# VectorE's order within a step: attention and scale operations ahead of convolution taps, maxima and statistics

**Profile.** The page is one execution under the profiler, slowest core; times in us unless marked ns, Lnnn a source line. Parts: engine busy times, 40 slices in busy tenths (PEclk is TensorE's granted clock), DMA queues, the critical chain, the costliest instruction groups (busy, mean ns, idle before and its releaser), DMA issues.

```text
span 1289.5 us, 24600 instructions; the slowest of 8 cores (1276.4 to 1289.5 us)
## 1 busy us (share of the span) xinstructions
PE 1110.8 (86%) x7994; PEld 767.6 (60%) x7994; DVE 973.1 (75%) x1710; ACT 745.0 (58%) x1209; POOL 141.6 (11%) x382
## 2 busy tenths in 40 slices
PE   0136656589999999999999999999999999999987
PEld 0124545466666767676666666676767676766433
DVE  3866566787978787878878696978787877868873
ACT  1258979856564747564656556464746565544730
POOL 0001502020202020110201020202020110000000
PEclk9997889789999999999999999999999999999999
DMA  8837814501010101010111101010101000000102
GB/s 246 266 144 255 298 60 164 170 12 66 34 66 34 51 17 66 34 66 34 66 34 34 67 33 67 33 67 24 51 26 67 34 34 34 34 34 34 66 34 82
DMA packets 23453, 97.92 MB, mean 76 GB/s; under 512 B 2848, under 2 KB 5536, under 8 KB 17952
## 3 DMA queue, kind: packets, MB, share of 16 engines
q1 hardware_dynamic: 23328, 96.35, 21.8%
HBM read 79.56 MB, written 16.78 MB: 75 GB/s over the span
## 4 chain that ended last, share of the span: by engine, by line
PE 55%; DVE 21%; issue 11%; DMA 5%; ACT 5%; SPq 1%; DVEq 1%; POOL 0%; ACTq 0%; POOLq 0%
PE psE L381 12%; PE psF L381 12%; PE psA L342 11%; PE psB L342 10%; DVE sb_bst L569 3%; DMA sb_raw<-w2r 3%; DVE sb_yv L674 3%; DVE sb_h L657 2%; DMA sb_raw<-w1r 2%; PE psC L367 2%; PE psD L367 2%; DVE sb_h L725 2%; DVE sb_cols L584 2%; DVE sb_acc L690 2%; ACT sb_raw L855 1%
## 5 line engine op out<-in xcount | busy, mean ns | idle before, releaser
L381 PE MATMUL psE<-sb_w2q,sb_h 128*128 128x512 fp8e4 x1024 | 388.5, 379 | 9.6 <-ACT sb_g L969 5.9
L381 PE MATMUL psF<-sb_w2q,sb_h 128*128 128x512 fp8e4 x1024 | 388.3, 379 | 0.0
L342 PE MATMUL psB<-sb_xqT,sb_w1q 128*128 128x256 bf16 x2048 | 252.8, 278 | 19.7 <-DVE sb_w1q L547 15.8
L342 PE MATMUL psA<-sb_xqT,sb_w1q 128*128 128x256 bf16 x2048 | 253.4, 278 | 12.7 <-DVE sb_w1q L547 10.7
L342 PEld LDWEIGHTS psB<-sb_xqT,sb_w1q 128*128 128x128 fp8e4 x2048 | 203.5, 100 | 71.5 <-issue 21.9
L342 PEld LDWEIGHTS psA<-sb_xqT,sb_w1q 128*128 128x128 fp8e4 x2048 | 203.8, 100 | 64.9 <-issue 14.9
L381 PEld LDWEIGHTS psE<-sb_w2q,sb_h 128*128 128x128 f16 x1024 | 100.1, 98 | 111.9 <-issue 15.1
L725 DVE TENSOR_TENSOR sb_h<-sb_h,sb_rb 128x1024 int16<-128x1024 f16 x128 | 156.0, 1219 | 5.6 <-ACT sb_rb L855 3.5
L381 PEld LDWEIGHTS psF<-sb_w2q,sb_h 128*128 128x128 f16 x1024 | 100.2, 98 | 98.5 <-issue 0.3
L914 ACT ACTIVATE sb_h<-psC,sb_convb 128x256 f16<-128x256 f32 x144 | 60.3, 470 | 137.5 <-PE psC L367 137.1
L914 ACT ACTIVATE sb_h<-psD,sb_convb 128x256 f16<-128x256 f32 x144 | 60.3, 470 | 137.0 <-PE psD L367 136.8
(11 more groups left out here) (133 smaller groups left out, 1226.3 us busy)
## 6 DMA issues: line engine op xcount, KB each, us to landing
sb_raw<-w2r SPq DMA_DIRECT2D x26, 1024.0 KB, 6.9
sb_xin<-x SPq DMA_DIRECT2D x16, 1024.0 KB, 5.3
sb_raw<-w1r SPq DMA_DIRECT2D x16, 1024.0 KB, 16.4
sb_xres<-x SPq DMA_DIRECT2D x32, 512.0 KB, 4.1
out<-sb_g SPq DMA_DIRECT2D x32, 512.0 KB, 2.9
sb_basis_f<-basis SPq DMA_DIRECT2D x1, 512.0 KB, 8.7
sb_basisT_f<-basisT SPq DMA_DIRECT2D x1, 512.0 KB, 8.6
sb_coef_f<-qc SPq DMA_DIRECT2D x1, 128.0 KB, 3.4
```

The costliest lines, as they stand in the source:

```text
L342: mm = t.matmul(out=psAB[m % 2][:, cc * 256:(cc + 1) * 256], lhsT=w1q[:, 2 * m + cc, dk, :], rhs=xqT[p % 2][:, dk, :], start=(dk == 0), st ...
L381: mm = t.matmul(out=bank[:, 0:512], lhsT=ring[i % 3][:, c, 2 + tl * 128: 130 + tl * 128], rhs=w2q[:, c, o:o + 512], start=(c == 0), stop=( ...
```

**Old kernel.**

| what | value |
|---|---|
| time, median of 3 | 1291.84 us |
| profiled execution: time; span of the slowest core | 1291.08 us; 1289.5 us |
| busy in the span: PE, DVE (VectorE), ACT (ScalarE) | 86%, 75%, 58% |
| PE busy in 0-200, 200-300 us | 85.66 us, 72.80 us |
| PE busy in each 100 us from 300 to 1200 us | 96.49 to 98.81 us, granted clock 1.00 |
| DVE busy in each 100 us from 300 to 1200 us | 76.37 to 83.35 us |
| convolution tap on VectorE (L674, L678), mean | 478, 484 ns |
| running maximum (L690), mean | 684 ns |
| eviction of the first product (L657), mean | 687 ns |

**Reference program.**

```python
xn = _layernorm(x)
# linear attention with decay, projections factored through a basis of 128 columns
scores = (xn @ q_w) @ (xn @ k_w).T * decay_weights
s = (scores @ (xn @ v_w)) @ o_w.T * out_scale
# feed-forward, activations rounded to 8 bits by row, weights to -1, 0, 1
h = bit_linear(xn, w1)                  # 1024 -> 4096
h = depthwise_conv1d(h.transpose(0, 2, 1), conv_w, conv_b)   # 3 taps along rows
h = _silu(h.transpose(0, 2, 1))
g = _silu(bit_linear(h, w2))            # 4096 -> 1024
x = x + s * g
```

**Patch.** In the step body of VectorE, the block of small operations (`row_scale`, `mean_w`, `absmax_x`, `scale_col`, `attention_q`, `attention_mask`, `state`) now stands directly behind the eviction and the rounding, ahead of `conv_v`, `absmax_h`, `add_res`, `stats`. `quant_x` stays at the end. No operation is added, removed or resized, and no other engine's program changes. In steps 4 and 5 the order comes out as before.

```diff
                 if do_q:
                     quant_h(i_q, k_q, 1)
-                for back in (2, 1):
-                    ...
-                                conv_v(u // 16, u % 16, cc)
-                if m % 2 == 1:
-                    ...
-                        absmax_h(i, b)
-                if m in (1, 9) and 0 <= p - 3 < NG:
-                    add_res(p - 3, m // 8)
                 if m == 5 and 0 <= p - 2 < NG:
                     row_scale(p - 2)
                 if p == 1 and m == 5:
                     mean_w(1, psH, 2)
-                if has_a and m in (5, 6):
-                    stats(p + 2, m - 5)
                 if has_e:
                     if m == 1:
                         absmax_x(e, 1)
                     if m == 2:
                         absmax_x(e, 0)
                         if p >= 0:
                             scale_col(e)
-                    if m == 4:
-                        quant_x(e, 1)
-                    if m == 5:
-                        quant_x(e, 0)
                     if m == 6:
                         attention_q(e)
                     if m == 7:
                         attention_mask(e)
                     if m == 9:
                         state(e, 1)
                     if m == 11:
                         state(e, 0)
+                for back in (2, 1):
+                    ...
+                                conv_v(u // 16, u % 16, cc)
+                if m % 2 == 1:
+                    ...
+                        absmax_h(i, b)
+                if m in (1, 9) and 0 <= p - 3 < NG:
+                    add_res(p - 3, m // 8)
+                if has_a and m in (5, 6):
+                    stats(p + 2, m - 5)
+                if has_e and m == 4:
+                    quant_x(e, 1)
+                if has_e and m == 5:
+                    quant_x(e, 0)
```

More of the change, by code:

```diff
@@ L808, in vector_program @@
                     quant_h(i_q, k_q, 1)
+                if m == 5 and 0 <= p - 2 < NG:
+                    row_scale(p - 2)
+                if p == 1 and m == 5:
+                    mean_w(1, psH, 2)
+                if has_e:
+                    if m == 1:
+                        absmax_x(e, 1)
+                    if m == 2:
+                        absmax_x(e, 0)
+                        if p >= 0:
+                            scale_col(e)
+                    if m == 6:
+                        attention_q(e)
+                    if m == 7:
+                        attention_mask(e)
+                    if m == 9:
+                        state(e, 1)
+                    if m == 11:
+                        state(e, 0)
                 for back in (2, 1):
```

**Effect.** Faster: a run takes 2.3% less time than it did.

The changed kernel takes 1263.65 us (median of 4 runs, 1263.35 to 1264.15) against 1291.87 us before (1291.8 to 1292.54): 28.2 us less, ratio 0.977 with a 95% interval of 0.9755 to 0.9787. In the profiled execution the slowest core's span goes from 1289.5 to 1262.6 us.

A forecast was written before the change was run, and what follows sets the result against it. The prediction took TensorE to set the pace from 300 to 1200 us. Three waits of 20.4 us, less perhaps 2, plus 1 to 5 from the first phases, made about 21 us: 1271 us, 8 times in 10 between 1264 and 1281.

The forecast's parts named there:

- All three waits go nearly completely: TensorE's waits on VectorE for scaled queries, scale's diagonal and masked scores, once per phase each, nearly vanish: 20.4 us.
- 20.4 us: Gain from TensorE's three waits over 11 phases: 8.8 for scaled queries, 7.3 for the diagonal, 4.3 for masked scores.
- Less perhaps 2 for newly exposed waits: Deduction from the gain for small waits newly exposed once the three waits go: perhaps 2 us.
- Plus 1 to 5 us from the first phases: First phases have the same waits, but VectorE and weight loads limit, so most is taken back: 1 to 5 us gained.
- Three waits as three independent terms: Each wait judged by work its operation passes: queries' 0.8 us disappears; diagonal 0.96 against 0.7; mask 1.65 against 0.4.
- Slower through waits of the moved operations: Moved mask and state updates wait 0.8 us each on VectorE: 2.4 us a phase against 1.9 gained, about 1297 us; chance 0.04.

**Why the direction and the cause were right and the size too small.**

**The main cause.** VectorE's order made TensorE stop three times in a phase: for the scale's diagonal (`scale_col`), the scaled queries (`attention_q`) and the masked scores (`attention_mask`), which stood behind convolution taps, maxima and statistics that TensorE was not waiting for. The change put them ahead, and the stops went. From the start of phase 3 to the last first-product matmul, a stretch that is the same on every core within 0.05 us, TensorE took 889.3 us before and 862.3 after, 27.0 us less of the 28.2 in all. With these three operations alone moved it was 862.3 us too, and the kernel took 1260.4 us; with the full change in a second set, 1260.0 us; with the two state updates alone, 1291.1 us against 1290.6 us before. Without the second profile the state updates would have looked like a cost of 3 us: the first profile of the full change began phase 3 at 300.5 us on its slowest core, the second at 295.6.

**"All three waits go nearly completely": right.** The three waits, 20.4 us from 320 to 1180 us before, are absent after the change, and TensorE is busy 99.98% of the time from 400 to 1100 us.

**"20.4 us": the term that was mis-sized; the three waits were worth 27.0 us.** The forecast took for their price the idle time that the trace writes ahead of the instruction that waited. A matmul's record reaches 0.16 us past the moment at which the next could have started (0.82 us recorded for six convolution matmuls, 0.66 us from their start to the next one in an unbroken stream). At each stop this run-out counts as busy. Taken from the start of one step to the start of the next, a stop cost 0.89 us for the diagonal, 0.94 for the queries and 0.56 for the mask, where the rows call about 0.66, 0.77 and 0.39 idle. The window from 320 us also left out the first of 12 stops for the diagonal. With 11 stops for each of the others that makes 27.2 us; with all 34 recorded idle times it would be 21.1. TensorE's busy share has the same error: 97.3% of 400 to 1100 us looked like 2.7% to be had, and a usual phase became 3.4% shorter (69.17 to 66.79 us, a factor of 1.036, where the busy share rose by a factor of 1.027). The time spent in weight loads comes nearer: 68.03 us of each 100 before, 70.65 after, a factor of 1.039. The Trainium skill, "Perfetto Trace Analysis", section Identifying the Most-Contended Engine, says that matmul busy time is not a good measure of how close TensorE is to its limit, and names weight-load busy time as a better one. This case's traces agree, with the numbers just given.

**"Less perhaps 2 for newly exposed waits": not needed.** The one new stop cost 0.3 us: in one phase the rounding of the second block of hidden channels ended at 541.54 us, the second product that takes it started at 541.69, and the step took 4.60 us in place of 4.30. In the other phases it is close: the rounding ends at 741.90 us in one whose TensorE takes it at 742.10.

**"Plus 1 to 5 us from the first phases": inside the range, but not known well.** The mean start of the second product came forward by 1.8 us in the first profile of the changed kernel and by 3.3 us in the second (264.1 to 262.3 and 260.8 us). The start-up differs by several us from core to core and set to set, so the agreement may be chance. Two sets of runs of the changed program, 1263.65 and 1260.03 us, differ by as much.

**Three waits as three independent terms: wrong, without an effect on the sum.** The forecast argued for each operation from the work that it was moved ahead of. With the queries alone moved the kernel took 1290.5 us, ratio 0.9989: TensorE came to the masked scores 0.94 us earlier and waited there longer, 14.9 us in total where it had been 4.3. In the phase looked at, VectorE runs from step 4 to the masked scores with no gap over 0.2 us, and they started 10.92 us after step 6 began, as before (10.93). With the mask moved as well it was 1273.8 us. The diagonal pays by itself (1277.6 us), because VectorE idles 2.09 us between it and that run. That three separate terms could be added was luck: it held because the change moved all three.

**Slower through waits of the moved operations: did not happen.** Queries and masked scores start with no idle time ahead of them in the phase shown, and with the state updates alone moved the kernel took 1291.1 us against 1290.6.

**What to carry to other kernels.**

Size a stop of a pipelined engine by start to start of the same step with and without it, not by the idle time ahead of the late instruction: here 34 stops held 21.1 us of recorded idle time and gave back 27.0 us. Where a saturated engine waits several times on one that works without a gap, ask for each wait what sets the late operation's start: moving only the first just hands the wait to the next (queries alone: nothing; queries and mask: 17.9 us). VectorE, 80% busy, held up a TensorE that could reach 100%; its order decided. Putting first what TensorE waited for cost 0.3 us in all here, since the displaced work had room within its step nearly everywhere.

**What the runs showed of the hardware.**

A 256-column matmul at full granted clock is recorded as 273 ns (median of the first product's) while the next one starts 109 ns later (16 of them in 1.75 us, 735.62 to 737.37), so 0.16 us of the record lies under the next one in a stream. At a stop this part comes on top of the idle time that is recorded: 0.94 us lost where 0.77 was written. The Trainium skill, "TensorE: Matmul & The Clock Gate", section Single matmul latency, gives (398 + N) / 2.4 ns for a single one at full clock; by this formula the estimate for 256 columns is 272.5 ns, of which 166 ns do not depend on N. The record has the same 273 ns, but its ends are modelled by the profile, so no run here measures that figure by itself.
